# Gated-slot attention: the four per-head products for the normed, gated output become two products over all heads

### What does this kernel compute?

```python
o = jnp.transpose(_chunk_abc(q, k, v, s), (0, 2, 1, 3))
g = (hidden_states @ Wg).reshape(b, t, H, DV)
o = o * jax.lax.rsqrt(jnp.mean(jnp.square(o), axis=-1, keepdims=True) + EPS) * g_norm_weight
o = o * (g * jax.nn.sigmoid(g))
return o.reshape(b, t, VALUE_DIM) @ Wo
```

### What was edited?

The outputs are multiplied by the gate in one VectorE instruction over all four heads, straight after the mask of the new scores and ahead of the clip, with a semaphore of its own (`og_out`). When the root is there, a second instruction multiplies that product, in place in SBUF, by the root, broadcast over the 128 values of each head. The four instructions, one for each head, that did both products at once are gone. The last step of the stage, which has no step after it, calls both in a row.

```diff
@@ def _(dve):
+            def o_gate(G, b):
+
+                dve.wait_ge(c["p_o"], done(G))
+                dve.wait_ge(c["gate_out"], done(G))
+                nc.vector.tensor_tensor(pairs(c3(o[:, b, :])), ps_os, pairs(c3(gate[:, b, :])), ALU.mult)\
+                    .then_inc(c["og_out"], 1)
+
             def o_norm(G, b):
 
+                dve.wait_ge(c["og_out"], done(G))
                 dve.wait_ge(c["ms_pow"], done(G))
-                dve.wait_ge(c["gate_out"], done(G))
-                for h in range(GH):
-                    v = slice(h * DV, (h + 1) * DV)
-                    last = nc.vector.scalar_tensor_tensor(o[:, b, v], ps_o(h), ms[:, b, 2, h:h + 1],
-                                                          gate[:, b, v], ALU.mult, ALU.mult)
-                last.then_inc(c["o_out"], 1)
-
+                nc.vector.tensor_tensor(c3(o[:, b, :]), c3(o[:, b, :]),
+                                        ms[:, b, 2, :].unsqueeze(2).broadcast_to([P, GH, DV]), ALU.mult)\
+                    .then_inc(c["o_out"], 1)
@@ def step(H, b, ...)
                 nc.vector.tensor_tensor(pairs(attn_m[:, b, :, :]), ps_as,
                                         tri.unsqueeze(1).unsqueeze(1).broadcast_to([P, 2, 2, P]),
                                         ALU.mult).then_inc(c["at_out"], 1)
+                if prev:
+                    o_gate(H - 1, n)
                 if nxt:
                     clip(H + 1)
                 if prev:
                     o_norm(H - 1, n)
@@ after the last step
+            o_gate(NG * STEPS - 1, 1)
             o_norm(NG * STEPS - 1, 1)
             o_low(NG * STEPS - 1, 1)
```

More of the change, by code:

```diff
@@ L275, in abc_stage @@
                  "wt_out", "sq_out", "rz_out", "at_out", "clip_out", "ot_lo", "ok_out", "max_out", "sub_out",
-                 "s_add", "sum_out", "w_out", "gate_out", "bt_out", "y_add", "ss_out", "r_add", "o_out",
+                 "s_add", "sum_out", "w_out", "gate_out", "bt_out", "y_add", "ss_out", "r_add", "o_out", "og_out",
                  "e_add", "sum_sq", "sum_eps", "ms_eps", "ms_pow", "e_lo", "esum_hi", "esum_lo")
@@ L585, in _ @@
                                         "s_add", "sum_out", "w_out", "gate_out", "bt_out", "y_add",
-                                        "ss_out", "r_add", "o_out")))
+                                        "ss_out", "r_add", "o_out", "og_out")))
             def clip(H):
```

### What does the profiler show before the change?

The page is one execution under the profiler, slowest core; times in us unless marked ns, Lnnn a source line. Parts: engine busy times, 40 slices in busy tenths (PEclk is TensorE's granted clock), DMA queues, the critical chain, the costliest instruction groups (busy, mean ns, idle before and its releaser), DMA issues. The chain is left out here.

```text
span 2054.1 us, 39738 instructions
## 1 busy us (share of the span) xinstructions
PE 1805.2 (88%) x13587; PEld 1556.3 (76%) x13587; DVE 1390.3 (68%) x2986; ACT 837.5 (41%) x2008; POOL 830.0 (40%) x1165
## 2 busy tenths in 40 slices
PE   5999999999999999982699999999999966839990
PEld 3888888888888888871488888888888845738880
DVE  5777777777777777768766666666777646615545
ACT  3444444444444444421355555555555541213330
POOL 3333433344333433324433444444444315737770
PEclk9999999999999999985799999999999967969995
DMA  2100010002950000000110010010000042277755
GB/s 91 47 0 0 0 48 0 0 0 78 308 3 0 1 1 0 0 0 8 68 38 0 1 42 0 0 42 0 0 1 0 0 164 82 93 186 207 206 167 220
DMA packets 72760, 108.20 MB, mean 53 GB/s; under 512 B 24988, under 2 KB 53980, under 8 KB 72028
## 3 DMA queue, kind: packets, MB, share of 16 engines
q1 hardware_dynamic: 62300, 77.38, 13.6%
q0 software_dynamic: 9216, 25.44, 3.5%
q10 hardware_dynamic: 1152, 4.19, 0.5%
HBM read 62.17 MB, written 45.09 MB: 52 GB/s over the span
## 5 line engine op out<-in xcount | busy, mean ns | idle before, releaser
L1391 POOL TENSOR_TENSOR b_rot<-b_by_cos,b_by_sin 128x512 f32<-128x512 f32 x128 | 164.8, 1288 | 363.4 <-DVE b_by_sin L1293 359.7
L788 POOL TENSOR_TENSOR a_ms<-a_ms,a_esq 128x4 f32<-128x4 f32 x64 | 14.3, 223 | 442.4 <-DVE a_ms L704 442.4
L1875 POOL DMA_INDIRECT ys<-m_yb,m_dest x128 | 122.8, 960 | 73.2 <-ACT m_yb L1974 43.0
L1251 ACT ACTIVATE b_prob<-b_sc,b_nmax 128x128 f32<-128x128 f32 x256 | 99.7, 391 | 52.5 <-DVE b_nmax L1335 52.5
L596 DVE RECIPROCAL a_rz<-a_ps_sz 128x256 f32<-128x256 f32 x64 | 112.5, 1757 | 3.2 <-PE a_ps_sz L344 3.2
L555 ACT ACTIVATE a_sq<-a_ps_og 128x512 f32<-128x512 f32 x64 | 38.2, 597 | 176.6 <-PE a_ps_og L450 161.2
L678 DVE TENSOR_TENSOR a_mix_m<-a_ps_av,square_consts 128x512 f32<-128x512 f32 x64 | 44.3, 692 | 94.0 <-PE a_ps_av L430 94.0
L1142 PE MATMUL b_ps_o<-b_pT,b_V 128*128 128x64 f32 x512 | 100.0, 277 | 0.0
L1142 PE MATMUL b_ps_o<-b_pT,b_Vs 128*128 128x64 f32 x512 | 96.5, 270 | 0.7 <-ACT b_pT L1224 0.7
L1305 DVE TENSOR_TENSOR b_oT_lo<-b_ps_o,b_oT_hi 128x512 fp32r<-128x512 f32 x64 | 44.3, 692 | 67.7 <-ACT b_oT_hi L1229 67.7
L1142 PEld LDWEIGHTS b_ps_o<-b_pT,b_Vs 128*128 128x128 f32 x512 | 83.3, 193 | 6.2 <-ACT b_pT L1224 1.1
(11 more groups left out here) (344 smaller groups left out, 6295.4 us busy)
## 6 DMA issues: line engine op xcount, KB each, us to landing
xs<-a_zeros SPq DMA_DIRECT2D x32, 528.0 KB, 14.7
m_xb<-xs SPq DMA_DIRECT2D x32, 528.0 KB
wgu_all<-wgu SPq DMA_DIRECT2D x4, 2048.0 KB, 15.1
m_wd<-wd SPq DMA_DIRECT2D x2, 2048.0 KB, 17.5
f_got<-ys SPq DMA_DIRECT2D x8, 512.0 KB, 15.3
f_got<-ys ACTq DMA_DIRECT2D x8, 512.0 KB, 15.2
X<-x SPq DMA_DIRECT2D x2, 1024.0 KB, 7.2
a_w_raw<-Wv SPq DMA_DIRECT2D x4, 512.0 KB, 5.9
```

Of the source, the lines that this page charges most:

```text
L1251: last = nc.scalar.activation(prob[:, b, h, :], sc[:, b, h, :], ACT.Exp, bias=nmax[:, b, h:h + 1], accum_out=den[:, b, 0, h:h + 1])
L1391: nc.gpsimd.tensor_tensor(rot[:, i, :, :], by_cos[:, i, :, :], by_sin[:, i, :, :], ALU.add)\
L1875: pool.indirect_dma_start(ys, bass.IndirectOffsetOnAxis(ap=dest[:, i % HOMES, j:j + 1], axis=0), yb[:, i % RING, j // 2, j % 2, :], None). ...
```

### What were the times without the change?

| | before |
|---|---|
| median of the timed runs | 2058.79 us |
| the profiled execution | 2055.9 us |
| its span in the profile | 2054.1 us |
| TensorE matmuls busy | 1805.2 us (88%) |
| TensorE weight loads busy | 1556.3 us (76%) |
| VectorE busy | 1390.3 us (68%) |
| ScalarE busy | 837.5 us (41%) |
| GpSimd busy | 830.0 us (40%) |
| the four products (256 instructions) | 71.4 us, 341 ns each |

### What did the forecast say?

TensorE was taken to bound the gated-slot stage, waiting for o each step; 0.14 us gained over about 60 steps makes 8 us, hence 2050.5 us, range 2035 to 2061.

### Faster or slower?

New time over old: 0.9974, so close to no change.

| | before | after |
|---|---|---|
| median of 16 runs | 2057.30 us | 2052.35 us |
| ratio, with its 95% interval | | 0.9974 (0.9966 to 0.9982) |
| the profiled execution | 2055.9 us | 2052.46 us |
| its span | 2054.1 us | 2050.7 us |
| VectorE busy | 1390.3 us | 1408.4 us |

The kernel became faster by 5.3 us (0.26% of 2057.3) although VectorE does 18 us more work. This is the timeline of one step after the change, with start, duration and instruction; it answers to the earlier trace rows.

A forecast was written before the change was run, and what follows sets the result against it.

The forecast's parts named there:

- TensorE sets the pace and waits for o: Gated-slot stage: TensorE runs almost without gaps in a 13.67 us step, except waiting for o, 0.27 us by modelled ends.
- an undisturbed product: Second product ahead of the transposes of o, were it undisturbed: gain 0.42 us a step, for about 2034 us.
- The first product costs 0.68 us and fits into the 0.82 us that VectorE idles ahead of the clip: Gate product, 512 columns from PSUM: costs 0.68 us like the masked product, within 0.82 us idle; clip does not move.
- The second product takes 0.97 us, since GpSimd's sum runs beside it; a step gains 0.14 us: Root product ahead of the transposes: 0.42 us overlap with GpSimd's sum loses about 0.28 us, ending near 302.90.
- the prediction's adverse case: Second product stands still during GpSimd's sum, runs into its next operation: 0.1 to 0.2 us lost a step, about 2066 us.
- GpSimd is not slowed: Where VectorE subtracted the maxima beside a 0.40 us GpSimd cast, VectorE lost some 0.26 us; the cast was not slowed.
- About 60 steps gain, 8 us in all, and nothing else on TensorE takes it back: Whole stage: 0.14 us over about 60 waiting steps is 8 us; nothing else on TensorE is close enough to reclaim it.

### Why was the prediction right, and where it was not?

The kernel became 5.3 us faster because TensorE waits less for o. In a step of 13.67 us it stood still for 0.27 us until VectorE's four products of 1.11 us were done. The product with the gate now lies in time in which VectorE idled ahead of the clip (its instruction that bounds the slot scores of the next step), and the step is 13.51 us. With the same two instructions but the first of them behind the clip, the kernel took 2078.73 us instead of 2052.35, and the step 13.96 us: the place of the first product is the cause, not the smaller number of instructions.

- *TensorE sets the pace and waits for o.* Right. Its idle time ahead of the transposes of o went from 22.8 to 8.0 us over the stage. More than the 0.27 us of a step could be had there, as the prediction allowed: with GpSimd's sum out of the way the step lost 0.44 us, where 0.42 us were forecast for an undisturbed product.
- *The first product costs 0.68 us and fits into the 0.82 us that VectorE idles ahead of the clip.* Right: 0.68 us, and 0.22 us of the idle time are left.
- *The second product takes 0.97 us, since GpSimd's sum runs beside it; a step gains 0.14 us.* It takes 0.96 us, and a step gained 0.16. With the sum moved out of the way the product took 0.68 us, the step 13.23 us and the kernel 2038.27 us; the same move in the kernel before left it at 2056.91 us (ratio 0.9998, 0.9986 to 1.0010). The size was right, but the rule that gave it was not, so that the size came out was luck. I had taken the product to go on at a third of its speed beside GpSimd. In the profiles it does not go on at all: where the sum ran 0.21, 0.41 and 0.59 us into it, it took 0.75, 0.96 and 1.14 us, which is 0.07, 0.28 and 0.46 us over 0.68, always the overlap less 0.13 to 0.14 us. Beside the split of weights at a change of group it took 1.32 us with an overlap of 0.76, which fits, too. For the overlap of the steady step both rules give the same number. That the product stands still was the prediction's adverse case, and it was counted 0.13 us a step too dear.
- *GpSimd is not slowed.* Wrong as a rule: GpSimd is held up where VectorE starts clearly first. Before, VectorE's subtraction of the maxima and a GpSimd cast began within 0.01 us of each other (303.86 and 303.87); the subtraction took 0.68 us and the cast 0.40. After, the subtraction began 0.08 us ahead of that cast (317.19 and 317.27) and took 0.43, and the cast 0.60. The Trainium skill, SBUF — State Buffer, section "Who interferes with whom", says that a VectorE instruction with two SBUF inputs contends with a GpSimd instruction that reads SBUF; "Issue order, not op shape, decides who blocks." By that rule the product waits for the sum to end, and the trace agrees but for the 0.13 us, with the 0.96 us beside a sum and 0.68 without one.
- *About 60 steps gain, 8 us in all, and nothing else on TensorE takes it back.* This step failed. The steps between the group changes kept their 0.16 us: 48 of them (63 from first to last, less four at each change, the first and the last two) make some 7.5 us. But the four steps around a change of group, 55.00 us before, took 56.23 us in one profile of the changed kernel (15.98 + 14.63 + 12.78 + 12.84), and there are three such places. Two things gave the time back there. VectorE has no idle time ahead of the clip in that step, so the first product is not free, and the second took 1.32 us, as a GpSimd split of weights of 3.20 us still runs beside its first 0.76 us: the transposes of o came 2.17 us after TensorE's wait for the mask, where it was 1.39. And TensorE had its clock at the lower level (1.2 of 2.4 GHz) for 3.4 us in 11 of 12 group changes with the two products in their new places (2 of 9 with the four), which made the step 1.0 to 1.6 us longer each time. One group change of the changed kernel stayed at full clock and took 54.71 us, 0.29 us less than before. Its profile had two falls in the stage of 856.51 us; less what their steps took beyond that one's (14.56 and 14.69 us to 13.10) the stage would be 853.5 us, an estimate, 8.9 us under the 862.40 us of before. So the falls are the larger part of what the 5.3 us that the runs gave lack of the 8 us forecast. The forecast of 2050.5 us was reckoned from 2058.79 us, the median of three runs, and sixteen gave 2057.30; so the gains, 8.3 and 5.3 us, are further apart than the times.

What was measured is that the lower clock goes with the changed product at the group change. What sets it off there is open. The second wait for o is a difference that the traces show, and ten of the eleven falls began during it or right after it, 1.6 to 2.3 us after the wait for the mask. But it was not isolated, one of the eleven falls began 0.9 us ahead of it, one such wait of 0.61 us passed without a fall, and with the four products the clock fell twice without it.

### What carries over to other kernels?

When an engine waits at a fixed place in every step, look for work in front of that wait whose inputs are there already and which fits into idle time further ahead; more work in all can then take less time. Before a product is moved to SBUF operands, see what GpSimd does at that moment: here a sum that could run elsewhere cost 14 us of 2052, nearly three times what the change had gained. And read the steps that are not like the others (the first one, the changes of group) by themselves, as a gain in the steady steps can be given back there.

### What did the runs show of the hardware that was not expected?

A VectorE product with both operands in SBUF stood still while GpSimd's operation ran beside it, but for 0.13 us: it took 0.68 us alone, and 0.75, 0.96 and 1.14 us with an overlap of 0.21, 0.41 and 0.59 us. The profile shows this standstill inside the product's duration and not as idle time ahead of it. Where VectorE came first, GpSimd waited (0.60 us for a cast of 0.40, 1.08 us for a subtraction of 0.73). The four products, which read one operand from PSUM, took 1.11 us with the sum beside them and without it.

After a wait of 1.7 us, TensorE's granted clock fell to the lower level in 2 of 9 cases where its matmuls then went on without another wait. It fell in 11 of 12 where a second wait of 0.3 to 0.6 us stood 1.5 to 1.9 us behind the first. The fall began 1.1 to 2.3 us after the first wait, once ahead of the second, and the lower level lasted 3.4 us. In that time a matmul of 512 columns took 0.63 us instead of 0.39.
